# A decoder layer on eight cores: the fourth merge piece moved ahead of the transposes, the cross queries of groups 4 to 7 spread over two steps, one class's key and value order turned, and the expert tile rounded by another engine

## The edit

- Start: `merge(3)` follows `merge(2)` at once, ahead of the transpose of z tile 0; ScalarE rounds the fourth piece ahead of its layernorm of tile 0; the merged weights are rounded ahead of z; the transposes of tiles 2 and 3 come ahead of `q_half(0, 0)`.
- Class 3: keys are projected ahead of values, and its value transposes come behind `transpose_p(5)`.
- Cross attention, steps k = 7, 11, 15, 19 (the queries of groups 4 to 7): the scores of head k + 5, which stood on both sides of the scores by key, now stand behind the first two of the four chunks of the query product, the third chunk follows, and the fourth is done in step k + 1; rounding and rest of the queries move along. VectorE takes the maxima of head k + 5 at the end of step k.
- The transpose of the first z tile of the feed-forward part comes ahead of `cross_times_v` in its step, its rest ahead of the sixth inversion, and the sixth normalisation comes one step earlier.
- End: ScalarE writes the rounded activations itself, then the unrounded ones; VectorE no longer copies them; `output(2)` comes ahead of `split_a(1)`.

The number of matmuls and their shapes stay as they are.

```diff
--- before.py
+++ after.py
@@ -318,7 +318,10 @@
 
         FIRST_QUERIES = {0: range(0, 1), 1: range(1, 2), 2: range(2, KC)}
         QUERY_STEPS = {(n - 2) * GH - 1 if n > 3 else max(FIRST_QUERIES): n for n in range(3, NG)}
+        SPREAD_QUERIES = {k: n for k, n in QUERY_STEPS.items() if n > 3}
+        LATE_QUERIES = {k + 1: n for k, n in SPREAD_QUERIES.items()}
         OUT_STEPS = {(STRIDE + 1) * GH + 1 + i: i for i in range(QT)}
+        NORMALISE_STEPS = {n * GH + (2 if n == NG - 2 else GH - 1): n - 1 for n in range(1, NG)}
         FFN_LN_STEPS = {k + 5: FFN_LN + i for k, i in OUT_STEPS.items()}
         CROSS_LN_STEPS.update(FFN_LN_STEPS)
 
@@ -420,9 +423,13 @@
 
             def class_all(r):
                 pe.wait_ge(cls_lo, QUARTERS * (r + 1))
-                class_project(r, 1, "cvT")
-                class_project(r, 0, "ck")
-                class_values(r)
+                if r == STRIDE - 1:
+                    class_project(r, 0, "ck")
+                    class_project(r, 1, "cvT")
+                else:
+                    class_project(r, 1, "cvT")
+                    class_project(r, 0, "ck")
+                    class_values(r)
 
 
             def q_half(c, end):
@@ -644,14 +651,14 @@
             merge(0)
             merge(1)
             merge(2)
+            merge(3)
             pe.wait_ge(ident_in, 16)
             transpose_z(0)
-            merge(3)
             transpose_z(1)
             bias_row()
-            q_half(0, 0)
             transpose_z(2)
             transpose_z(3)
+            q_half(0, 0)
             bias_columns()
             q_half(1, 0)
             q_half(0, 1)
@@ -680,6 +687,8 @@
                 if i == TT - 1:
                     queries(1)
                 transpose_p(i)
+                if CLASS_STEPS.get(i) == STRIDE - 1:
+                    class_values(STRIDE - 1)
                 if i == TT - 2:
                     queries(0)
                 if i >= 1:
@@ -706,15 +715,17 @@
             for n in range(NG):
                 for j in range(GH):
                     k = n * GH + j
-                    if k + AHEAD < NH:
+                    if k + AHEAD < NH and k not in SPREAD_QUERIES:
                         cross_scores(k + AHEAD, (0,))
                     scores_by_key(n, j)
-                    if k + AHEAD < NH:
+                    if k + AHEAD < NH and k not in SPREAD_QUERIES:
                         cross_scores(k + AHEAD, (1,))
                     if k in MAX_STEPS:
                         max_rows(MAX_STEPS[k])
                     if j == 1 and n >= 1:
                         sums(n - 1)
+                    if j == 2 and k in CROSS_LN_STEPS:
+                        transpose_z(CROSS_LN_STEPS[k])
                     if j == 2 and n >= 1:
                         cross_times_v(n - 1)
                     if k in OUT_STEPS:
@@ -723,9 +734,13 @@
                         cross_output(0, OUT_STEPS[k])
                     if k in FIRST_QUERIES:
                         queries(3, FIRST_QUERIES[k])
-                    elif k in QUERY_STEPS:
-                        queries(QUERY_STEPS[k])
-                    if k in CROSS_LN_STEPS:
+                    elif k in SPREAD_QUERIES:
+                        queries(SPREAD_QUERIES[k], range(0, 2))
+                        cross_scores(k + AHEAD)
+                        queries(SPREAD_QUERIES[k], range(2, KC - 1))
+                    elif k in LATE_QUERIES:
+                        queries(LATE_QUERIES[k], range(KC - 1, KC))
+                    if j != 2 and k in CROSS_LN_STEPS:
                         transpose_z(CROSS_LN_STEPS[k])
                     if k == NH - 1:
                         encode(0)
@@ -822,7 +837,7 @@
             sp.dma_start(mask_u8[MASK_ROW:MASK_ROW + 1, :, :].rearrange("p r s -> p (r s)"), t["mask"]
                          ).then_inc(mask_in, 16)
             for r in range(STRIDE):
-                units.filled(sp, "ck", r)
+                units.filled(sp, "ck" if r < STRIDE - 1 else "cvT", r)
                 if r + 1 < STRIDE:
                     load_class(r + 1)
                 else:
@@ -1027,17 +1042,27 @@
                     at = slice(part * CLASS // QUARTERS, (part + 1) * CLASS // QUARTERS)
                     nc.scalar.copy(cls[:, HI, at], cls_raw[:, LO, at]).then_inc(done, 1)
 
-            def class_all(r):
+            def class_vT(r):
                 src = units.filled(act, "cvT", r)[:, 0:KEYS]
                 if r >= 2:
                     units.filled(act, "cv", r - 2)
                 nc.scalar.activation(vT[:, r % 2, :], src, ACT.Identity, bias=c_bv[:, r:r + 1]
                                      ).then_inc(units.s_free("cvT", r), 1)
+
+            def class_keys(r):
                 src = units.filled(act, "ck", r)[:, 0:KEYS]
                 if r >= 1:
                     act.wait_ge(k_stored[r - 1], 16)
                 nc.scalar.activation(k_hl[:, HI, :], src, ACT.Identity, bias=c_bk[:, r:r + 1]
                                      ).then_inc(units.s_hi("ck", r), 1)
+
+            def class_all(r):
+                if r == STRIDE - 1:
+                    class_keys(r)
+                    class_vT(r)
+                else:
+                    class_vT(r)
+                    class_keys(r)
 
             def merged(c):
                 nc.scalar.copy(amat[:, HI, c, :], units.filled(act, "merged", c)).then_inc(units.s_hi("merged", c), 1)
@@ -1114,18 +1139,18 @@
             m_round(0)
             m_round(1)
             m_round(2)
+            m_round(3)
             ln_apply(0)
-            m_round(3)
+            merged(0)
             ln_apply(1)
+            merged(1)
+            ln_apply(2)
+            merged(2)
+            merged(3)
             z_hi(0)
-            merged(0)
-            merged(1)
-            merged(2)
             z_hi(1)
-            merged(3)
-            ln_apply(2)
+            ln_apply(3)
             nc.scalar.copy(bias_row_sb[0:2, :], units.filled(act, "bias_row")[0:2, :]).then_inc(units.s_free("bias_row"), 1)
-            ln_apply(3)
             z_hi(2)
             z_hi(3)
             ln_apply(4)
@@ -1185,8 +1210,10 @@
                         max_rows(MAX_STEPS[k])
                     if k in CONTEXT_STEPS:
                         ctx_hi(CONTEXT_STEPS[k])
-                    if k in QUERY_STEPS:
-                        cross_q(QUERY_STEPS[k])
+                    if k == max(FIRST_QUERIES):
+                        cross_q(3)
+                    elif k in LATE_QUERIES:
+                        cross_q(LATE_QUERIES[k])
                     if k in WO_STEPS:
                         round_rows(wo_in, wo_raw, wo, WO_STEPS[k], wo_hi)
                     if k in W1_STEPS:
@@ -1215,8 +1242,9 @@
             act.wait_ge(expert_in, 16)
             nc.scalar.copy(up[:, HI, :], up_raw).then_inc(up_hi, 1)
             for blk in range(NBLK):
-                nc.scalar.activation(af[:, blk, :], units.filled(act, "a", blk), ACT.Relu, bias=ba_dn
-                                     ).then_inc(units.s_free("a", blk), 1)
+                src = units.filled(act, "a", blk)
+                nc.scalar.activation(a_hl[:, blk, :], src, ACT.Relu, bias=ba_dn).then_inc(a_hi, 1)
+                nc.scalar.activation(af[:, blk, :], src, ACT.Relu, bias=ba_dn).then_inc(units.s_free("a", blk), 1)
 
 
         @block.vector
@@ -1280,6 +1308,10 @@
                 src = units.rounded(dve, "ck", r)[:, 0:KEYS]
                 nc.vector.scalar_tensor_tensor(k_hl[:, LO, :], src, c_bk[:, r:r + 1], k_hl[:, HI, :].bitcast(FP32),
                                                ALU.add, ALU.subtract).then_inc(units.s_free("ck", r), 1)
+                if r < STRIDE - 1:
+                    class_values(r)
+
+            def class_values(r):
                 src = units.filled(dve, "cv", r)[:, 0:KT * P].rearrange("p (c d) -> p c d", d=P)
                 nc.vector.tensor_copy(v_sb[:, r, :, :], src).then_inc(units.s_free("cv", r), 1)
 
@@ -1417,9 +1449,8 @@
                 nc.vector.tensor_tensor(up[:, LO, :], up_raw, up[:, HI, :].bitcast(FP32), ALU.subtract).then_inc(up_lo, 1)
 
             def split_a(blk):
+                dve.wait_ge(a_hi, blk + 1)
                 units.left(dve, "a", blk)
-                nc.vector.tensor_copy(a_hl[:, blk, :], af[:, blk, :]).then_inc(a_hi, 1)
-                dve.wait_ge(a_hi, blk + 1)
                 nc.vector.tensor_tensor(a_hl[R:P, blk, :], af[R:P, blk, :], a_hl[R:P, blk, :].bitcast(FP32),
                                         ALU.subtract).then_inc(a_lo, 1)
 
@@ -1444,17 +1475,17 @@
             ln_stats(2)
             dve.wait_ge(bq_split, 1)
             nc.vector.tensor_tensor(bq_hl[:, :, LO], bq, bq_hl[:, :, HI].bitcast(FP32), ALU.subtract).then_inc(bq_split, 1)
+            merged(0)
+            merged(1)
+            ln_stats(3)
+            merged(2)
+            merged(3)
             z_lo(0)
-            merged(0)
-            ln_stats(3)
-            merged(1)
```

(26 more changed lines are left out.)

## What the kernel has to compute

```
x = x + self_attention(layernorm(x))       # x: (4, 1024, 512), causal, one head, scale 1/sqrt(512)
x = x + cross_attention(layernorm(x), ctx) # 16 heads of 32; head h sees keys s with (s - h) % 4 == 0
z = layernorm(x)
base = z @ W_base + b_base
h = relu(z @ Wd1[e] + bd1[e])              # 8 experts, H = 128
recon = h @ Wd2[e] + bd2[e]
idx = argmin_e mean((recon - z) ** 2)      # per batch
a = relu(z @ Wa_down[idx] + ba_down[idx])  # R = 64
x = x + base + a @ Wa_up[idx] + ba_up[idx]
```

## Baseline

| | us |
|---|---|
| median of 3 runs | 370.3 |
| lowest, highest | 370.09, 392.57 |
| the profiled execution | 370.13 |
| its span, slowest core (5) | 368.3 |
| spans of the cores | 364.4 to 368.3 |
| TensorE matmul busy | 356.2 (97%) |
| VectorE, ScalarE, GpSimd busy | 258.8, 169.9, 133.6 |
| chain that ended last: TensorE, VectorE, DMA | 76%, 11%, 5% |

### Profiler output for the unedited kernel

The page is one execution under the profiler, slowest core; times in us unless marked ns, Lnnn a source line. Parts: engine busy times, 40 slices in busy tenths (PEclk is TensorE's granted clock), DMA queues, the critical chain, the costliest instruction groups (busy, mean ns, idle before and its releaser), DMA issues.

```text
span 368.3 us, 5331 instructions; the slowest of 8 cores (364.4 to 368.3 us)
## 1 busy us (share of the span) xinstructions
PE 356.2 (97%) x1926; PEld 283.4 (77%) x1926; DVE 258.8 (70%) x457; ACT 169.9 (46%) x317; POOL 133.6 (36%) x149
## 2 busy tenths in 40 slices
PE   8799999999999999999899999999999999999994
PEld 8588888988988887775665676458888888887983
DVE  1685755574584749888999478646799987768754
ACT  3588324353233611476556424727064754656410
POOL 4247641200010008255997746415715200000170
PEclk9999999999999999999999999999999999999999
DMA  7970031420504552044442331051200000000013
GB/s 194 319 218 0 4 142 44 124 62 2 184 3 130 162 144 65 14 100 120 121 115 61 99 104 31 1 174 57 71 0 0 3 0 3 0 0 0 6 40 116
DMA packets 12860, 27.91 MB, mean 76 GB/s; under 512 B 2273, under 2 KB 4450, under 8 KB 11682
## 3 DMA queue, kind: packets, MB, share of 16 engines
q1 hardware_dynamic: 12754, 27.17, 25.5%
q0 software_dynamic: 80, 0.39, 0.4%
HBM read 19.04 MB, written 2.10 MB: 57 GB/s over the span
## 4 chain that ended last, share of the span: by engine, by line
PE 76%; DVE 11%; DMA 5%; POOL 3%; issue 2%; SPq 1%; ACT 1%; POOLq 0%; DVEq 0%; ACTq 0%
PE psum L367 45%; PE psum L603 12%; PE psum L496 4%; DVE cmx L1338 4%; PE psum L527 3%; PE psum L546 3%; PE psum L568 2%; DMA f_v<-in_s_wqk 2%; PE psum L375 2%; PE psum L556 2%; POOL xs L891 2%; DMA wv<-p 1%; DMA f_expert<-in_expert_rows,row 1%; DVE zt L1257 1%; DVE stats L1235 1%
## 5 line engine op out<-in xcount | busy, mean ns | idle before, releaser
L1338 DVE TENSOR_REDUCE cmx<-psum 128x2 f32<-128x512 f32 x64 | 42.3, 681 | 11.8 <-PE psum L527 11.4
L1083 ACT ACTIVATE f_v<-psum 128x512 f32<-128x512 f32 x64 | 34.7, 596 | 22.9 <-PE psum L546 22.9
L1391 DVE SCALAR_TENSOR_TENSOR f_zt<-psum,smalls,f_v 128x512 f32<-128x512 f32 x64 | 43.3, 742 | 0.0
L864 POOL TENSOR_SCALAR rstd<-mv 128x1 f32<-128x1 f32 x24 | 5.9, 246 | 101.4 <-DVE mv L1237 100.8
L899 POOL TENSOR_TENSOR f_pt<-f_v 128x512 f32<-128x512 f32 x24 | 31.3, 1313 | 18.5 <-PE psum L556 10.1
L1108 ACT ACTIVATE f_zt<-f_zt 128x1024 f32<-128x1024 f32 x32 | 33.5, 1052 | 1.3 <-DVE f_zt L1391 1.3
L527 PEld LDWEIGHTS psum<-keys,wv 97*128 97x128 f32 x128 | 21.9, 189 | 15.4 <-issue 8.3
L1101 ACT ACTIVATE f_p<-psum,smalls 128x512 f32<-128x512 f32 x16 | 11.0, 688 | 49.1 <-PE psum L367 49.1
L367 PE MATMUL psum<-zt,q 128*128 128x256 f32 (+3 forms) x192 | 33.5, 329 | 0.0
L367 PEld LDWEIGHTS psum<-zt,q 128*128 128x128 f32 x192 | 29.4, 189 | 2.6
L527 PE MATMUL psum<-keys,wv 97*128 97x256 f32 x128 | 27.3, 299 | 2.5 <-DVE cmx L1338 1.4
(11 more groups left out here) (155 smaller groups left out, 707.5 us busy)
## 6 DMA issues: line engine op xcount, KB each, us to landing
f_cwq<-in_classes SPq DMA_DIRECT2D x4, 1024.0 KB, 7.1
xs<-in_x SPq DMA_DIRECT2D x8, 256.0 KB, 10.1
wv<-p SPq DMA_DIRECT2D x16, 128.0 KB, 2.5
wv<-inv SPq DMA_DIRECT2D x16, 128.0 KB, 2.5
f_v<-in_s_wqk SPq DMA_DIRECT2D x3, 512.0 KB, 8.3
f_wv<-in_s_wvT SPq DMA_DIRECT2D x1, 1024.0 KB, 13.2
cross_keys<-inv SPq DMA_DIRECT2D x4, 256.0 KB, 6.8
keys<-cross_keys SPq DMA_DIRECT2D x4, 256.0 KB, 3.4
```

What stands on the lines that cost most here:

```text
L1083: nc.scalar.activation(cpT[:, n % 2, j, c, :], stps[:, c, :], ACT.Exp, scale=cross_scale).then_inc(cp_done, 1)
L1338: nc.vector.tensor_reduce(cmx[:, k // 2 % 4, at:at + 2], sps[:, s, :].rearrange("p (a n) -> p a n", a=2), AX.X, ALU.max).then_inc(cmax_don ...
L1391: nc.vector.scalar_tensor_tensor(diff[:, u % 2, c, :], units.filled(dve, "rec", u, c), b2[:, e, c:c + 1], zf[:, blk, c, :], ALU.add, ALU.s ...
```

## Measured

Slower: a run takes 0.69% more time than it did.

| | before | after |
|---|---|---|
| median, us | 370.32 | 373.36 |
| lowest, us | 370.09 | 371.19 |
| ratio, 95% interval | | 1.0069, 1.0042 to 1.0097 |
| span of the profiled execution, slowest core | 368.3 | 369.4 |
| spans of the cores | 364.4 to 368.3 | 364.2 to 369.4 |

The kernel became slower by 0.7%, where 0.5% faster was forecast. Measured a second time, beside two of the experiments, the same kernel had a ratio of 1.0022 (0.9993 to 1.0052). The profiled execution, 371.19 us, was the fastest of the first five; the other four each had a core over 370 us, which this trace doesn't show.

What follows compares the result with a forecast made beforehand. TensorE was taken as the bound, its matmuls filling 356.2 of 368.3 us. Gains of 0.4 + 0.3 + 1.2 + 0.35 = 2.2 us, less about 0.5 for new waits, gave 370.3 - 1.7 = 368.6 us, range 366.8 to 370.6.

Steps and rivals of the forecast that it cites:

- the cross attention's 1.2 us: Cross attention: moving a chunk to the next step, scores amid the query product, saves half of TensorE's 2.4 us waits, 1.2 us.
- The rival that it named: Cross attention: stacked queries of groups 4 to 7 land late, TensorE waits 1.0 us at each, the 1.2 us lost: 373.8 us.
- The start, 0.4 us: Start: ScalarE rounds the fourth merge piece before its layernorm, so it starts 1.0 us earlier; much given back, 0.4 us kept.
- The class 3 keys, 0.3 us: Class 3: projecting keys ahead of values hides TensorE's wait for the rest of its keys, a gain of 0.3 us.
- The end, 0.35 us: End: one of VectorE's six last outputs moves ahead of the second split, 0.35 us; ScalarE's extra pass brings no gain.

## Afterwards

### Why the prediction was wrong

The prediction was 368.6 us, a gain of 0.5%, from four small terms. The kernel took 373.36 us against 370.32 us (ratio 1.0069, 1.0042 to 1.0097), and 370.36 us against 369.54 us when measured again (1.0022, 0.9993 to 1.0052).

**The main cause: where the maxima stand in VectorE's order.** The change spreads the query products of four steps (7, 11, 15 and 19) over two steps each. It puts the scores of head k + 5 in the middle of the product, and VectorE takes their maxima at the very end of the step, behind a normalisation and the rest of the maxima's rows. In steps 11 and 15 the rest of a quarter of the output weight stands ahead of them too. TensorE has only one chunk, 0.87 us, between those scores and the next, which need the maxima. It stood still for 0.82 us at the start of step 12 and 1.83 us at the start of step 16; behind the other two steps, where that weight isn't split, it did not wait for them. On seven of eight cores the cross attention grew from 107.8 to 108.1 us before to 108.5 us or more. The proof is by both ways. The spread alone, put into the kernel before, gave a ratio of 1.0104 (1.0066 to 1.0142). The kernel after with VectorE's maxima exchanged with that weight's rest, and nothing else, gave 0.9942 (0.9912 to 0.9972), with 107.86 to 107.98 us for the cross attention on all eight cores.

**The clock multiplies the pause.** Behind the pause of 1.8 us the granted clock of three cores of eight fell to 0.50, the level of 1.2 GHz, for 3.4 us; on those cores the cross attention took 110.03 to 110.14 us, 1.5 us more than on the five others. The metric is the slowest core of eight, so a loss that falls on some cores in each execution is nearly always paid. With the maxima early the pauses there were 0.7 us at most, and no core fell. The Trainium skill, "TensorE: Matmul & The Clock Gate", section "What's actually happening", has the two levels set by how busy the engine has been of late. The traces agree as far as they go: in the cross attention every stretch at 0.50 began within, or at most 1.5 us behind, a pause of 1.4 us or more. The prediction had no term for the clock.

**A rarer stall makes the longest executions.** In some executions the rest of the output weight's third quarter (step 13) took 7.6 to 7.8 us on one core in place of 1.7 us, because GpSimd's unbroken row of instructions kept it waiting, and TensorE stood still for 5.6 to 5.7 us for the maxima behind it; there the cross attention took 114.4 and 114.9 us. Such a core sets the time: its span was 370.7 and 372.4 us. In the traces of kernels with the maxima last, this instruction began 0.1 to 0.4 us behind the start of a GpSimd instruction on 27 of 32 cores; with the maxima early it began 1.0 us behind it on all eight, as in the kernel before on seven, and was done in 0.9 us or less. Executions whose slowest core took 370 to 374 us were four of the first five of the kernel after and four of twelve when measured again, five of thirteen with its start put back to the old order, five of seven with the spread alone, four of 53 of the kernel before and none of twelve with the maxima early. Only two of them were traced, one of the kernel after and one with the old start, and both had this stall; that the others had it too is likely and not shown. How many such executions fall into a measurement moves its median: in the second measurement of the kernel after, the four took 372.1 to 372.7 us and the other eight had a median of 369.8 us.

**The step of the prediction that failed: the cross attention's 1.2 us.** It took half of TensorE's waits for maxima and queries (2.4 us) as a gain, on the ground that the spread "evens the work that VectorE gets". It never followed VectorE's own order through one of the changed steps. The trace of before was enough to do so: in steps 11 and 15 VectorE's rest of the output weight took 1.5 to 1.7 us, a normalisation 0.68 us and a pair of maxima 1.2 to 1.4 us, against the quarter of a query product (3.0 us in all) that TensorE had left. In place of the gain came 0.65 us of pauses on nearly every core, 1.5 us of lower clock on some, and the stall. The 2.4 us were also those of one core: on the other seven of the kernel before the two waits came to 1.0 to 1.3 us. With the order mended the spread gains nothing: the cross attention takes 107.9 us as before, while with the query products whole again and the rest of the change kept it takes 107.6 to 107.7 us on the cores that no transfer delays.

**The rival that it named was the wrong wait.** The way to the other side was priced at 373.8 us, near the time measured, but as late stacked queries, 1.0 us at each of four groups. The slowest core of the traced execution had no wait for a transfer at all, so the nearness of that number is luck.

**The start, 0.4 us, had the right sign and was too small.** The new order alone, on the kernel before, began the cross attention 0.86 us earlier in the mean of the cores, and gave a ratio of 0.9964 (0.9938 to 0.9990). Both halves of its reason are in the traces, in other sizes: the fourth piece of the merged weights began 1.35 us earlier (1.0 was forecast) and ended 1.43 us earlier, and of this 0.57 us was given back between it and the cross attention.

**The class 3 keys, 0.3 us, held.** That wait is gone, and the time from the end of the fourth piece to the first scores by key of the cross attention is 0.3 to 0.4 us shorter in the mean of the cores where the keys come first: 132.1 us before and 131.7 us with the old start and the keys first, 132.7 us with the new start alone and 132.3 to 132.4 us with both (the execution with the clock of 0.81 left out).

**The end, 0.35 us, held too, though it was not run by itself.** From the start of the sum of the expert losses to the end of the last output it is 17.2 to 17.4 us in the mean of the cores in the five traces with the new end, and 17.6 to 17.7 us in the three with the old one.

**What the whole would have been.** Without the spread the change gave 0.9933 (0.9903 to 0.9963), with the spread and the maxima early 0.9942: gains of 0.6 to 0.7%, a little over the 0.5% forecast. That the forecast would then have been near is in part luck, for more than half of its 1.7 us was the 1.2 us that never came, and the start gave more than its share. The earlier transpose in the feed-forward part had no term in the sum; a wait of 0.3 us stood near it on the slowest core before and after. The spread was a loss of 1.0% and turned the sum.

**What stays open.** In the first profiled execution all eight cores showed a clock of 0.81 from 14 to 15 us on, for 7.6 to 15.1 us, which is worth an estimated 1.4 to 2.9 us (0.19 of that time). It was not there when the same kernel was profiled again, nor in three other kernels with the same start, and on every core it began ahead of the fourth piece, the first matmul that the change moves. So it is no fixed consequence of the change, but what set it off isn't known. It may be a part of why the first ratio is above the second, but one of the first five executions took 372.93 us with a core of each die at a mean clock of 1.000, so such a time came without the 0.81 on all cores too. What decides whether the VectorE instruction gets in between two GpSimd instructions isn't known either.

### What to carry to other kernels

When work moves on one engine, walk through the other engines' order in that step: an instruction that was early on a producer and is now last behind unrelated work is a wait, even where both engines have the same busy time as before. Place what the bottleneck engine waits for ahead of what only has to be done some steps later; here two instructions exchanged were worth 0.8% (1.0022 against 0.9942). On eight cores price a pause of the matmul engine by its slowest core, with the lower clock that may follow it, and look at several executions, as a stall on one core in some of them moves the median.

### What the runs showed of the hardware

- A VectorE subtraction with both inputs in SBUF, 128x512, took 0.68 us undisturbed. Where it began while a GpSimd instruction of 1.3 us was running, it ended 1.8 us behind that instruction's start, whether it had begun 0.1 us behind it (and took 1.7 us) or 1.0 us (and took 0.84 us): it had waited for the GpSimd instruction to end. Twice it took over 7.5 us, until GpSimd's unbroken row of six instructions ended. The Trainium skill, "SBUF — State Buffer", section "Who interferes with whom", says that a VectorE instruction with two SBUF inputs contends with a GpSimd instruction that reads SBUF, through ports that both share, and that with such a lock the one that issues first keeps them for the whole instruction while the other is fully blocked. The trace agrees that it blocks, but the wait was not always for one instruction: it lasted over six of them (7.78 us) on one core.
- Pauses of TensorE of 1.4 to 1.8 us were followed by a clock of 0.50 on some cores only; a pause of the same 1.8 us left others at 1.00. In the cross attention none fell behind a pause of 1.3 us or less.
- A clock of 0.81, which is neither 1.2 nor 2.4 GHz, was granted to all cores in one profiled execution of eight. The Trainium skill, "TensorE: Matmul & The Clock Gate", section "Seeing it yourself", tells of a current limit that takes a die to 13/16 of the clock once three of its cores run dense matmuls, and holds it while that load lasts. The value agrees; the duration does not, for the clock was back at 1.00 after 7.6 to 15.1 us while the matmuls went on (on the four cores where it was back by 24 us, TensorE was busy for all of the 14 us from 16 to 30 us), and the runs don't show why it came in one execution and not in others.
